# Four query projections of the next head group placed between the value sums of a group's last batch, and a new order of the DMA queue, in a two-layer cross-attention kernel

### Which function is being tuned?

```python
qh = (q_in @ wq + bq).reshape(b, q_len, H, K)
kh = (kv_in @ wk + bk).reshape(b, t, H, K)
vh = (kv_in @ wv + bv).reshape(b, t, H, K)
kh = jnp.concatenate([kh, jnp.broadcast_to(bias_k, (b, 1, H, K))], axis=1)
vh = jnp.concatenate([vh, jnp.broadcast_to(bias_v, (b, 1, H, K))], axis=1)
logits = jnp.einsum('bqhk,bthk->bhqt', qh, kh) / scale
weights = jax.nn.softmax(logits, axis=-1)
ctx = jnp.einsum('bhqt,bthk->bqhk', weights, vh).reshape(b, q_len, H * K)
return ctx @ wo + bo
```

### What does the change do?

Queries c = 0 to 3 of group G + 1 are issued just before value sum c of the last batch of group G on every engine that takes part (`early_at`), and are left out of the group's projections (`REST`). `qT` gets a layout with one block for each head. It lies over `pT`, whose even half the first four heads now fit. In the DMA queue, the saves and spreads of p0 stand later and behind the loads of ctxN, the load of the transposed context behind the loads of ctxN of the same step, and the one that stood four steps before a group's end at that end. The loads of the e column are one pair for each batch instead of one pair for all.

```diff
+EARLY = 4
...
-        if h >= 2:
+        if h >= EARLY - 1:
             items.append(("e", G, extra))
...
+REST = [items_[EARLY:] if 0 < G_ < NG else items_ for G_, items_ in enumerate(PROJ)]
...
+def early_at(G, i):
+
+    return [c for c in range(EARLY) if 0 < G < NG and sum_step(G - 1, NB - 1, c, 0) == i]
...
+def early(G):
+
+    return EARLY if 0 < G < NG else 0
...
-        qT = sb("qT", [P, 2, NB * BROWS], F32R, place["pT"])
+        qT = sb("qT", [P, MAXH, 2, ROWS], F32R, place["pT"])
...
-            return by_batch(qT[:, p_])[:, :, h * LQ:(h + 1) * LQ]
+            return by_batch(qT[:, h, p_])
...
-            def load_e(G):
+            def load_e(G, b):
...
                 for k in range(2):
...
+                    sp.dma_start(e_part[0:size, k, b * n:(b + 1) * n],
+                                 e_dram[G, k, b * size * n:(b + 1) * size * n].rearrange("(t r) -> r t", r=size),
+                                 allow_slow_non_contiguous=True).then_inc(S.e_in[b], 16)
...
@@ SyncE: the DMA queue
-                for j in range(FIRST_JOB[G], FIRST_JOB[G + 1]):
+                for j in range(FIRST_JOB[G] + early(G), FIRST_JOB[G + 1]):
                     load_jobs(j + 1 + MS + STAGE)
-                    if 0 < G < NG and j - FIRST_JOB[G] == 2:
+                    if 0 < G < NG and j - FIRST_JOB[G] == EARLY:
                         spread_p0(G - 1, NB - 1)
-                    if G < NG and j - FIRST_JOB[G] == heads(G) + 1:
-                        save_e(G)
-                    if G < NG and j - FIRST_JOB[G] == heads(G) + 3:
-                        load_e(G)
+                    if G < NG:
+                        at = j - FIRST_JOB[G] - heads(G) - (1 if G else 0)
+                        if at == 0:
+                            save_e(G)
+                        if at - (2 if G else 1) in range(NB):
+                            load_e(G, at - (2 if G else 1))
...
-                    if i < NB * n and i % n == n - 1:
-                        if i // n < NB - 1:
-                            load_ctxT(NB * G + i // n + 2)
-                        save_p0(G, i // n)
-                        if i // n > 0:
-                            spread_p0(G, i // n - 1)
+                    for c in early_at(G + 1, i):
+                        load_jobs(FIRST_JOB[G + 1] + c + 1 + MS + STAGE)
                     for b, c, k in sums_at(G, i):
                         if k == passes(G) - 1 and b < NB - 1:
                             load_ctxN(G, b + 1, c)
                         elif k == passes(G) - 1 and G < NG - 1:
                             load_ctxN(G + 1, 0, c)
-                    if i == group_steps(G) - 4:
-                        load_ctxT(NB * G + NB + 1)
+                    if i < NB * n - 1 and i % n == n - 1:
+                        load_ctxT(NB * G + i // n + 2)
+                    if n <= i < (NB + 1) * n and i % n == 1:
+                        save_p0(G, i // n - 1)
+                        if i // n > 1:
+                            spread_p0(G, i // n - 2)
+                load_ctxT(NB * G + NB + 1)
...
@@ GpSimd
+                    for c in early_at(G + 1, i):
+                        split(FIRST_JOB[G + 1] + c + MS)
...
@@ TensorE
-                for kind, g, h in PROJ[G]:
+                for kind, g, h in REST[G]:
...
+                    for c in early_at(G + 1, i):
+                        queries(G + 1, c)
                     for b, c, k in sums_at(G, i):
                         value_sums(G, b, c, k)
...
@@ ScalarE
+                    for c in early_at(G + 1, i):
+                        query_high(G + 1, c)
+                        key = JOBS[FIRST_JOB[G + 1] + c + MS][1]
+                        if by_scalar(key):
+                            tile_high(key)
                     for b, c, k in sums_at(G, i):
                         value_sum_high(G, b, c, k)
...
@@ VectorE
-            def extra_add(G):
+            def extra_add(G, b):
...
+                        if (i + 2) % tiles_of(G) == 0:
+                            extra_add(G, (i + 2) // tiles_of(G))
                         put_extra(first + i + 2)
...
+                    for c in early_at(G + 1, i):
+                        query_low(G + 1, c)
                     for b, c, k in sums_at(G, i):
                         value_sum_low(G, b, c, k)
```

More of the change, by code:

```diff
@@ L380, in build @@
         S.e_out = sem("e_out")
-        S.e_in = sem("e_in")
+        S.e_in = [sem(f"e_in{b}") for b in range(NB)]
         S.e_ready = sem("e_ready")
@@ L733, in save_e @@
                         .then_inc(S.e_out, 16)
-            def load_e(G):
-                size = tile_rows(G)
+            def load_e(G, b):
+                size, n = tile_rows(G), tiles_of(G)
                 sp.wait_ge(S.e_out, 32 * (G + 1))
                 if G:
-                    sp.wait_ge(S.e_ready, G)
+                    sp.wait_ge(S.e_ready, NB * (G - 1) + b + 1)
                 for k in range(2):
[L742 to L745, removed]
+                    sp.dma_start(e_part[0:size, k, b * n:(b + 1) * n],
+                                 e_dram[G, k, b * size * n:(b + 1) * size * n].rearrange("(t r) -> r t", r=size),
+                                 allow_slow_non_contiguous=True).then_inc(S.e_in[b], 16)
             def save_q(Q):
@@ L1598, in _ @@
             for G in range(NG + 1):
-                j = FIRST_JOB[G]
-                for kind, g, h in PROJ[G]:
+                j = FIRST_JOB[G] + early(G)
+                for kind, g, h in REST[G]:
                     if G == NG and (kind, h) == ("o", MAXH - 1):
@@ L1618, in _ @@
                         natural_high(G, 0, k - 5)
-                    if G in RAW_GROUPS and k in (3, 4):
-                        context_high(NB * G + k - 3)
+                    if G in RAW_GROUPS and k in (4, 5):
+                        context_high(NB * G + k - 4)
                     j += 1
@@ L1798, in fold_low @@
                 rest(qu_head(1, c, h), by_batch(proj_bank(key)), qu_head(0, c, h)).then_inc(S.proj_done, 1)
-            def extra_add(G):
-                n, size = NB * tiles_of(G), tile_rows(G)
-                dve.wait_ge(S.e_in, 32 * (G + 1))
-                nc.vector.tensor_tensor(e_col[0:size, 0:n], e_part[0:size, 0, 0:n], e_part[0:size, 1, 0:n], ALU.add)\
+            def extra_add(G, b):
+                n, size = tiles_of(G), tile_rows(G)
+                a = slice(b * n, (b + 1) * n)
+                dve.wait_ge(S.e_in[b], 32 * (G + 1))
+                nc.vector.tensor_tensor(e_col[0:size, a], e_part[0:size, 0, a], e_part[0:size, 1, a], ALU.add)\
                     .then_inc(S.e_ready, 1)
@@ L1810, in put_extra @@
                 size, at = tile_rows(G), n - TILE[G, 0, 0]
-                dve.wait_ge(S.e_ready, G + 1)
+                dve.wait_ge(S.e_ready, NB * G + TILES[n][1] + 1)
                 if n < 2:
@@ L1993, in _ @@
             for G in range(NG + 1):
-                k = 0
+                k = early(G)
                 late = None
-                for kind, g, h in PROJ[G]:
+                for kind, g, h in REST[G]:
                     if G == NG and (kind, h) == ("o", MAXH - 1):
@@ L2015, in _ @@
                         if G < NG:
-                            extra_add(G)
+                            extra_add(G, 0)
                             put_extra(TILE[G, 0, 0])
@@ L2020, in _ @@
                             projected(g, c)
-                    if G in RAW_GROUPS and k in (3, 4) and kind != "e":
-                        context_low(NB * G + k - 3)
+                    if G in RAW_GROUPS and k in (4, 5) and kind != "e":
+                        context_low(NB * G + k - 4)
                     k += kind != "e"
```

### Where does the old version spend its time?

How to read it: one execution, slowest core, us unless ns; L and a number is a source line. 1 busy time by engine, 2 the same in 40 slices (tenths; PEclk the granted TensorE clock), 3 DMA queues, 4 the chain that set the end, 5 groups by cost and what they waited for, 6 DMA issues and landing times.

```text
span 2299.4 us, 34450 instructions
## 1 busy us (share of the span) xinstructions
PE 2138.0 (93%) x11876; PEld 2005.5 (87%) x11876; DVE 1310.6 (57%) x3230; ACT 1119.5 (49%) x2520; POOL 845.6 (37%) x770
## 2 busy tenths in 40 slices
PE   6999999999999899899998999999899989898999
PEld 5889898988989889898998989899899878787899
DVE  5647475564647546464764646476354577668341
ACT  4434445443444543443453444355366476557464
POOL 4133342523335243333523334252455411022355
PEclk9999999999999999999999999999999999999999
DMA  4745444474544545455454545545343665755243
GB/s 145 199 109 149 112 122 65 117 205 106 152 112 107 94 118 140 109 126 132 100 96 116 148 107 126 130 106 99 102 151 112 162 178 149 203 147 138 75 123 116
DMA packets 231410, 293.32 MB, mean 128 GB/s; under 512 B 112456, under 2 KB 157640, under 8 KB 231240
## 3 DMA queue, kind: packets, MB, share of 16 engines
q1 hardware_dynamic: 231240, 291.14, 49.5%
HBM read 258.84 MB, written 28.95 MB: 125 GB/s over the span
## 4 chain that ended last, share of the span: by engine, by line
PE 64%; DMA 13%; ACT 8%; DVE 7%; issue 3%; POOL 3%; SPq 2%; ACTq 0%; POOLq 0%; DVEq 0%
PE bank L1027 59%; DMA ctxN_raw<-in_ctx 8%; PE bank L1136 2%; DMA k<-k_parts 2%; DMA stage<-in_wk 2%; POOL mring L939 1%; DVE QU L1731 1%; ACT QU L1438 1%; ACT mring L1438 1%; PE bank L1101 1%; ACT pT L1438 1%; ACT prob L1488 1%; POOL ctxN L984 1%; ACT prob L1554 1%; PE bank L1307 1%
## 5 line engine op out<-in xcount | busy, mean ns | idle before, releaser
L939 POOL TENSOR_TENSOR mring<-stage,mring 128x512 fp32r<-128x512 f32 x389 | 514.4, 1328 | 344.0 <-ACT mring L1438 329.2
L1027 PE MATMUL bank<-pT,ctxN 128*128 128x500 f32 (+3 forms) x2304 | 491.9, 365 | 63.6 <-DVE ctxN L1731 32.5
L1731 DVE TENSOR_TENSOR QU<-bank,QU 128x400 fp32r<-128x400 f32 (+2 forms) x512 | 275.9, 570 | 375.2 <-ACT QU L1438 373.9
L1027 PEld LDWEIGHTS bank<-pT,ctxN 128*128 128x128 f32 (+1 forms) x2304 | 389.5, 199 | 114.2 <-DVE ctxN L1731 37.1
L1027 PE MATMUL bank<-ctxT,QU 128*125 128x362 f32 (+1 forms) x2496 | 455.8, 333 | 11.8 <-DVE ctxT L1731 6.3
L1027 PEld LDWEIGHTS bank<-ctxT,QU 128*125 128x125 f32 (+1 forms) x2496 | 418.6, 186 | 22.9 <-issue 8.4
L984 POOL TENSOR_TENSOR ctxN<-ctxN_raw,ctxN 128x384 fp32r<-128x384 f32 x144 | 147.3, 1033 | 554.8 <-ACT ctxN L1438 554.8
L1027 PE MATMUL bank<-hT,mring 128*128 128x400 f32 x1656 | 327.6, 350 | 11.4 <-ACT hT L1438 7.0
L1027 PEld LDWEIGHTS bank<-hT,mring 128*128 128x128 f32 x1656 | 306.0, 191 | 20.4 <-issue 7.6
L1438 ACT ACTIVATE QU<-bank 128x400 fp32r<-128x400 f32 (+2 forms) x512 | 238.5, 500 | 155.3 <-PE bank L1027 152.4
L1438 ACT ACTIVATE pT<-bank 128x375 fp32r<-128x375 f32 (+2 forms) x336 | 152.4, 454 | 231.6 <-PE bank L1136 205.8
(11 more groups left out here) (110 smaller groups left out, 2711.9 us busy)
## 6 DMA issues: line engine op xcount, KB each, us to landing
ctxT<-c_parts SPq DMA_DIRECT2D x96, 724.0 KB, 5.7
ctxN_raw<-in_ctx SPq DMA_DIRECT2D x192, 192.0 KB, 3.6
k<-k_parts SPq DMA_DIRECT2D x96, 181.0 KB, 3.7
stage<-in_wq SPq DMA_DIRECT2D x64, 256.0 KB, 2.6
stage<-in_wk SPq DMA_DIRECT2D x64, 256.0 KB, 2.6
stage<-in_wv SPq DMA_DIRECT2D x64, 256.0 KB, 2.6
stage<-in_wo SPq DMA_DIRECT2D x64, 256.0 KB, 2.6
stage<-in_fa SPq DMA_DIRECT2D x64, 256.0 KB, 2.6
```

The costliest lines, as they stand in the source:

```text
L939: nc.gpsimd.tensor_tensor(lo, src, f32(hi), ALU.subtract).then_inc(S.w_ready, 1)
L1027: mm = pe.matmul(dst, parts_l[a], parts_r[b], start=first and k == 0, stop=last and k == len(order) - 1)
L1731: return nc.vector.tensor_tensor(dst, src, f32(hi), ALU.subtract)
```

### What were the times without the change?

| | before |
|---|---|
| median of 2 runs | 2305.45 us (2302.83 to 2308.08) |
| the profiled execution, its own time | 2301.14 us |
| its span | 2299.4 us |
| granted TensorE clock, mean | 0.969 |
| TensorE matmul busy | 2138.0 us (93%) |
| VectorE, ScalarE, GpSimd busy | 1310.6, 1119.5, 845.6 us |
| DMA moved | 293.32 MB, mean 128 GB/s |
| chain that ended last | PE 64%, DMA 13% (of it ctxN_raw 8%), ACT 8%, DVE 7% |

### Did it help?

The kernel now needs 2.8% less time.

| | before | after |
|---|---|---|
| median, all runs of the main comparison | 2296.39 us (2288.96 to 2308.08, 10 runs) | 2232.68 us (2226.11 to 2243.81, 11 runs) |
| the profiled execution, its own time | 2301.14 us | 2233.06 us |
| its span | 2299.4 us | 2230.7 us |
| TensorE matmul busy | 2138.0 us | 2114.3 us |
| granted TensorE clock, mean | 0.969 | 0.981 |

The ratio is 0.9718 (95% interval 0.9696 to 0.9739): 2.8% faster. The two profiled spans differ by 68.7 us. Of this, 23.7 us is TensorE *busy* time, with the same 11876 matmuls, and 45.0 us is its idle time.

A forecast was written before the change was run, and what follows sets the result against it. TensorE, busy for 93% of the span, bounds the kernel. 49 us of waits at stake, plus 3 to 6 us for queue order, less 8 to 12 us, leaves about 45 us: 2260 us, 2.0% faster, range 2240 to 2288.

The forecast's parts named there:

- its waits for ctxN: In the last batch's sums at ends of 5-head groups: eight waits on the split of ctxN, 32.5 us in total, would go.
- its waits for QU: At ends of 6-head groups: QU waits to 9.9 us, with three of four pT waits to 16.8 us, at stake.
- up to four queries, 8.8 us: Ahead of the sum that waits: queries of about 2.2 us each, together more than any single wait.
- I add 3 to 6 us for the queue order: DMA queue: ctxN sent ahead of the large context load and p0 waits helps the last group and some QU waits.
- the time at stake: TensorE idle at the eleven passages between groups: 32.5 + 16.8 = 49 us.
- take off 8 to 12 us for waits that only shrink or return: Projections: QU waits (1.34 us, seven like it) stay, and the first value projection has less cover; 8 to 12 us off.
- too little cover behind the last sum: First value projection: one or two queries of cover behind the last sum instead of five; part of the 8 to 12 us.
- the strongest counter-argument: Projection stage four queries shorter: weights arrive late, passages cost 5 us or more beyond savings, about 2320 us; slower by over 2% 0.03.
- The QU waits inside the projections: In the projections: a QU wait of 1.34 us, and seven like it, would stay.

### Why was the prediction wrong, and where it was right?

**The main cause of the outcome.** Before the change, the save of the small p0 column and the spread of the previous one (one row copied into 128 partitions, 250 KB) stood in the single DMA queue ahead of the context columns for the last batch's value sums. The first load behind them landed 7.0 to 8.2 us after its issue at the eight ends of 5-head groups, against 2.2 to 2.8 us without the spread in front; the stop of the queue at the save, until the last tile's softmax was done, held it for another 0.9 to 2.7 us. Moving only the p0 saves and spreads behind those loads, with no query moved, took the kernel from 2284.92 to 2212.24 us (ratio 0.9672, 0.9645 to 0.9699). That is at least the gain of the whole change (2.8% in one comparison, 2.3% in another). That the pair of transfers is the cause is shown by this run; that most of it is the spread's and not the stop's is read from the times of issue and landing, and no run separates them. The headline part, the early queries, gave 0.9768 alone, by hiding the same wait under work.

**Right: where the idle time lay.** The prediction said that TensorE bounds the kernel and that its waits for ctxN (the split context columns), and its waits for QU (the low part of a drained sum or of a folded query, made by VectorE) at the ends of 6-head groups, would go. ctxN waits fell from 32.5 us to none, QU waits from 34.7 to 2.9 us. It also said that up to four queries, 8.8 us, are more cover than any of these waits. The sum that waited was the second, with two queries (4.4 us) ahead of it, which is less than the longest wait of 5.87 us; with the early queries alone 1.7 us of ctxN waits stayed.

**Wrong step 1: "I add 3 to 6 us for the queue order".** The new queue order alone, with no query moved, measured 2213.77 against 2286.47 us, 73 us: ctxN waits went from 32.5 us to none and QU waits from 34.7 to 11.2 us, and the mean granted clock rose from 0.969 to 0.985. The prediction had read that the columns "are loaded only when the previous batch's sum has left the buffer" and took that for the cause of the waits. The loads do go out then, nearly all of them 0.03 us after the sum. But with the same rule and no spread in front of them they are in time: the wait came from the landing, 7.3 us at the fifth group against 2.4 us with the spread moved. The prediction never asked how long a load was under way, and so put the queue order at less than a tenth of its worth.

**Wrong step 2: the sum counted idle time only.** It took the time at stake for the length of the waits, and put the clock at nothing. TensorE was also slower after them: 27 matmuls took 7.78 us behind a wait of 3.42 us, at a mean granted clock of 0.78, where the rate ahead of it gives 6.8 us. The mean granted clock was 0.969 before and 0.981 after. Matmuls ran at 1.2 or at 2.4 GHz, so the time at the lower level is twice what is missing from 1: 143 us of 2299.4 and 85 us of 2230.7. Half of the difference, an estimate of 29 us, is what that should give back; busy time fell by 23.7 us for the same matmuls. This term, a third of the gain in the profiled pair, was missing. The measured time lay 7 us under the range. The base has a part in that: the forecast set out from 2305.45 us, the median of two runs, and the ten runs of the comparison gave 2296.39 us, 9 us less. The gain was 63.7 us where 45 us had been forecast. The Trainium skill, "TensorE: Matmul & The Clock Gate", section "What's actually happening", says that the clock passes at half or at full rate according to how busy TensorE has been; its section "HAM oscillation — how this bites in real kernels" prices slow time at half its length. This case's traces agree: 29 us by that rule beside 23.7 us. Idle time as the cause was tested: with useless matmuls in the gaps, the clock did not fall behind any of the eight and the kernel took 0.9932 of its time.

**Wrong step 3: "take off 8 to 12 us for waits that only shrink or return".** 34.2 us came back, for a reason other than the one given. The prediction feared too little cover behind the last sum for the value projection. What came was that TensorE waited for the value projection's addition, and that for the spread of p0 (17 waits, 27.9 us), because this transfer now stood behind the first weight of the projections and 1.4 MB of transposed context, with four queries fewer to cover its 7 us. Issued at the group's end instead, it left 2.8 us of that wait and the changed kernel took 2194.08 us, where without that edit it took 2232.68 and 2231.51 us in two other comparisons. So the strongest counter-argument, late loads in a shorter projection stage, was right in kind; it took back about 38 us, but by a transfer that it did not name and not by weights (waits for split weights were 0.5 us), and the rest outweighed it. The QU waits inside the projections, which the prediction expected to stay, went: all QU waits after were 2.9 us, against 11.2 us with the new order alone. Why the early queries removed them is not shown.

**How the errors met.** In the wait rows of TensorE 71 us went and 34 us came back, 37 us net where the prediction had 45; other idle time gave 8 us more; the clock gave 24. Idle time fell by 45.0 us, as forecast, and that is luck: too much went and too much came back.

**What the early queries are worth.** Next to the new order alone they are worth nothing as they were placed (0.9689 without them, 0.9718 and 0.9771 with them). With the spread of the last p0 issued at the group's end they are worth something: 2194.08 against 2213.77 us on the same chip, 0.9%. That kernel also has the separate e loads, which were not tried by themselves, so the 0.9% is of both together.

### What carries over to other kernels?

When an engine waits for a transfer, take three times from the trace: when its buffer was free, when it was issued, and when it landed. The first gap is a queue that stopped (here 0.9 to 2.7 us), the second is what stands in front of it (here 7.0 to 8.2 us where 2.2 to 2.8 us were possible), and a long total wait of the queue (here 112.3 us at the save) says little about either. Put transfers that nobody awaits soon behind the loads that are needed next. Two edits that remove the same wait do not add up, and work moved over a boundary takes away the cover of every transfer that was timed by it, so follow each transfer that the next stage needs to its new distance. On TensorE count a wait of some microseconds at more than its length, and look at the granted clock behind it.

### What did the runs show of the hardware that was not expected?

- A wait of 3.42 us in a stream of dense matmuls was followed by a stretch at a mean granted clock of 0.78 over 7.78 us; over the kernel before, the lower level cost about 3% of the span (mean clock 0.969). With the waits mostly gone it cost 1.4% (0.986).
- Fifteen useless matmuls (3.64 us) in each of eight gaps made the kernel 0.7% faster (0.9911 to 0.9953).
- The spread of one p0 row over 128 partitions (250 to 300 KB written) took a median of 7.1 to 7.8 us from issue to landing in the changed kernel and in the one with the spread moved, where the 192 KB of context columns took 2.8 us in the changed kernel.
- In the kernel before, 43 loads of context columns were issued while a spread was under way, and none of them landed before it. At the ends of the 5-head groups the first one behind a spread took 7.0 to 8.2 us; with the spread moved away the same load took 2.2 to 2.8 us.
